# One block for the sequences and the experts, with list scatters rank by rank

### What does this kernel compute?

```python
def _L0_ffn_ref(x, wg, w1, w2, w3, sw1, sw2, sw3):
    ...
    cap = max(1, int(CAP_FACTOR * N * K / E))        # 1280
    w, idx = _gate(xf, wg)                           # top 4 of 32 experts
    fe = idx.reshape(-1)
    oh = jax.nn.one_hot(fe, E, dtype=jnp.int32)
    pos = (jnp.cumsum(oh, axis=0) * oh).sum(-1) - 1
    keep = pos < cap
    dest = jnp.where(keep, fe * cap + pos, E * cap)
    ...
    xe = xp[buf_tok].reshape(E, cap, DIM)
    h = jax.nn.silu(jnp.einsum('ecd,edh->ech', xe, w1)) * jnp.einsum('ecd,edh->ech', xe, w3)
    out = jnp.einsum('ech,ehd->ecd', h, w2) * buf_w.reshape(E, cap, 1)
    y = jnp.zeros((N + 1, DIM), x.dtype).at[buf_tok].add(out.reshape(E * cap, DIM))[:N]
    z = jax.nn.silu(xf @ sw1) * (xf @ sw3) @ sw2
    return (y + z).reshape(shape)

x = _layernorm(x + _L0_attn_ref(x, ...), axis=-1)
x = _layernorm(x + _L0_ffn_ref(x, ...), axis=-1)
```

### Which lines change?

Both parts become one block, and each engine goes from its last sequence straight to its first expert. The expert stage's buffers lie where the sequence stage's were (ATT, QS and KS come first in that memory; ROWS, SEL, IDX and other routing tiles get memory of their own), and waits at the head of each engine's part keep the order. The list scatters of a sequence go rank by rank, rank 3 first, each rank over its four tiles; in the last sequence each rank has its own semaphore. SyncE loads the weights of the first four experts after the last attention product; expert 0's list waits for rank 3 of the last sequence, that of expert 1 for rank 2 too, and so on: expert 0 can only be the smallest of a token's four.

```diff
+        ROWS = pair("ROWS", [P, TILES, ROW])
...
+        IDX = pair("IDX", [P, TILES, TOPK], I32)
         seq_scope = ExitStack()
         place = seq_scope
+        ATT = pair("ATT", [P, 4, TILES * SEQ])
+        QS, KS = pair("QS", [P, NH2, SEQ], BF16), pair("KS", [P, NH2, SEQ], BF16)
...
+        last_sent = [sem(f"last_sent{i}") for i in range(TOPK)]
...
-        seq_block = seq_scope.enter_context(nc.Block())
+        seq_scope.close()
+        place = ctx
+        DEEP, YDEEP = 4, 6
...
+        block = ctx.enter_context(nc.Block())
...
             run_sequences(iteration)          # SyncE
+            sp.wait_ge(pv_done, 4 * NB)
+            def weights(e):
+                for dst, src in ((W1, w1), (W3, w3), (W2, w2)):
+                    sp.dma_start(dst[e % DEEP][:, :], src[e]).then_inc(list_in[e % DEEP], 16)
+            for e in range(DEEP):
+                weights(e)
+            for i in range(2):
+                sp.wait_ge(x2_stored[i], 16 * NB // 2)
+            sp.wait_ge(xT_saved, 16 * NB)
+            sp.wait_ge(rows_sent[0], SENT * (NB // 2))
+            sp.wait_ge(rows_sent[1], SENT * (NB // 2 - 1))
+            for e in range(NE):
+                q = e % DEEP
+                after(sp, out_saved, (e - DEEP) * PER + 3)
+                if e < TOPK:
+                    sp.wait_ge(last_sent[TOPK - 1 - e], 16 * TILES)
+                sp.dma_start(LIST[q][:, :, :], slots_v[e]).then_inc(list_in[q], 16)
+                if e >= DEEP:
+                    weights(e)
...
             def scatter(f, at):               # GpSimd
-                tile, k = divmod(at, TOPK)
+                k, tile = TOPK - 1 - at // TILES, at % TILES
+                sent = last_sent[k] if f.n == NB - 1 else rows_sent[f.par]
...
-                ).then_inc(rows_sent[f.par], 16)
+                ).then_inc(sent, 16)
...
+            pe.wait_ge(pos_ready, NB)         # TensorE, ahead of its first expert
+            pe.wait_ge(lg_ready, NB)
+            pe.wait_ge(x2T_ready, NB)
+            pe.wait_ge(xf_ready, NB)
+            pe.wait_ge(o_saved, 4 * NB)
             transpose(0)
...
-        seq_scope.close()
-        moe_scope = ExitStack()
-        place = moe_scope
...
-        block = moe_scope.enter_context(nc.Block())
-        def _(sp):
-            for i in range(2):
-                sp.wait_ge(rows_sent[i], SENT * NB // 2)
-                sp.wait_ge(x2_stored[i], 16 * NB // 2)
-            sp.wait_ge(xT_saved, 16 * NB)
-            for e in range(NE):
-                q = e % DEEP
-                after(sp, out_saved, (e - DEEP) * PER + 3)
-                sp.dma_start(LIST[q][:, :, :], slots_v[e]).then_inc(list_in[q], 16)
-                for dst, src in ((W1, w1), (W3, w3), (W2, w2)):
-                    sp.dma_start(dst[q][:, :], src[e]).then_inc(list_in[q], 16)
```

More of the change, by code:

```diff
@@ L155, in build @@
         TICK, WARM = sb("TICK", [P, 1]), sb("WARM", [P, TILES])
+        ROWS = pair("ROWS", [P, TILES, ROW])
+        X2T = sb("X2T", [P, SEQ])
+        LG, ML = sb("LG", [P, TILES, NE]), sb("ML", [P, TILES, NE])
+        GM, GM8 = sb("GM", [P, TILES, GROUPS]), sb("GM8", [P, TILES, 8])
+        GR, KG = sb("GR", [P, TILES, GROUPS]), sb("KG", [P, TILES, GROUPS])
+        RMAX, NRMAX = sb("RMAX", [P, TILES]), sb("NRMAX", [P, TILES])
+        M8 = sb("M8", [P, TILES, 8])
+        MR = sb("MR", [P, TILES, NE])
+        SEL = sb("SEL", [P, TILES + 1, NE], BF16)
+        EXWM, ZW = sb("EXWM", [P, 2, TILES, NE]), sb("ZW", [P, 2, TILES])
+        EX, WM = EXWM[:, 0, :, :], EXWM[:, 1, :, :]
+        PB = sb("PB", [P, TILES, NE])
+        CARRY = sb("CARRY", [P, NE])
+        D8 = sb("D8", [P, TILES, 8])
+        IDX = pair("IDX", [P, TILES, TOPK], I32)
         seq_scope = ExitStack()
         place = seq_scope
+        ATT = pair("ATT", [P, 4, TILES * SEQ])
+        QS, KS = pair("QS", [P, NH2, SEQ], BF16), pair("KS", [P, NH2, SEQ], BF16)
         X, X1B, XFB = pair("X", [P, TILES, D]), pair("X1B", [P, TILES, D]), pair("XFB", [P, TILES, D])
@@ L180, in build @@
         H1 = sb("H1", [P, FFC, SEQ])
-        ROWS = pair("ROWS", [P, TILES, ROW])
-        X2T = sb("X2T", [P, SEQ])
-        LG, ML = sb("LG", [P, TILES, NE]), sb("ML", [P, TILES, NE])
-        GM, GM8 = sb("GM", [P, TILES, GROUPS]), sb("GM8", [P, TILES, 8])
-        GR, KG = sb("GR", [P, TILES, GROUPS]), sb("KG", [P, TILES, GROUPS])
-        RMAX, NRMAX = sb("RMAX", [P, TILES]), sb("NRMAX", [P, TILES])
-        M8 = sb("M8", [P, TILES, 8])
-        MR = sb("MR", [P, TILES, NE])
-        SEL = sb("SEL", [P, TILES + 1, NE], BF16)
-        EXWM, ZW = sb("EXWM", [P, 2, TILES, NE]), sb("ZW", [P, 2, TILES])
-        EX, WM = EXWM[:, 0, :, :], EXWM[:, 1, :, :]
-        PB = sb("PB", [P, TILES, NE])
-        CARRY = sb("CARRY", [P, NE])
-        D8 = sb("D8", [P, TILES, 8])
-        IDX = pair("IDX", [P, TILES, TOPK], I32)
         SC = ctx.enter_context(nc.psum_tensor("SC", [P, 4, 512], FP32))
@@ L271, in build, with ring @@
         SENT = 16 * TILES * TOPK
-        seq_block = seq_scope.enter_context(nc.Block())
-        @seq_block.sync
+        seq_scope.close()
+        place = ctx
+        DEEP, YDEEP = 4, 6
+        def ring(name, shape, dt=FP32, n=DEEP):
+            return [sb(f"{name}_{i}", shape, dt) for i in range(n)]
+        W1, W2, W3 = ring("W1", [P, D]), ring("W2", [P, D]), ring("W3", [P, D])
+        LIST, OUTB = ring("LIST", [P, CT, ROW]), ring("OUTB", [P, CT, D])
+        TAKEN, RANK, IDS = ring("TAKEN", [P, CT, NE], FP32, 2), ring("RANK", [P, CT], FP32, 2), ring("IDS", [P, CT], I32)
@@ new lines, in build @@
+        RSUM, WT = ring("RSUM", [P, CT], FP32, 2), ring("WT", [P, CT])
+        XE, SH, HT = pair("XE", [P, SEQ]), pair("SH", [P, SEQ]), pair("HT", [P, SEQ])
+        XSH, X2B = pair("XSH", [P, SEQ]), pair("X2B", [P, TILES, D])
+        ZX = sb("ZX", [P, NB, TILES, D])
+        Y4, RES = ring("Y4", [P, TILES, TOPK, D], FP32, YDEEP), ring("RES", [P, TILES, D], FP32, YDEEP)
+        SUMS = 8
+        FSTATS, FMV = ring("FSTATS", [P, TILES, 6], FP32, SUMS), ring("FMV", [P, TILES, 2], FP32, SUMS)
+        FVE, FRSTD, FSHIFT = (ring(n, [P, TILES], FP32, SUMS) for n in ("FVE", "FRSTD", "FSHIFT"))
@@ new lines, in build @@
+        list_in = [sem(f"list_in{i}") for i in range(DEEP)]
+        shared_in = [sem("shared_in0"), sem("shared_in1")]
+        scattered = [sem(f"scattered{i}") for i in range(DEEP)]
+        (tr_done, xe_ready, h_done, silu_done, ht_ready, ffn_done, out_saved, taken_ready, rank_ready, ids_ready) = (
+            sem(n) for n in ("tr_done", "xe_ready", "h_done", "silu_done", "ht_ready", "ffn_done", "out_saved",
+                             "taken_ready", "rank_ready", "ids_ready"))
+        rsum_ready, wt_ready = sem("rsum_ready"), sem("wt_ready")
@@ new lines, in build @@
+        y_in = [sem(f"y_in{i}") for i in range(YDEEP)]
+        out_stored = [sem(f"out_stored{i}") for i in range(YDEEP)]
+        (high_ready, low_ready, four_ready, total_done, fstats_done, faggr_done, feps_added, frstd_ready, shift_ready, res_ready) = (
+            sem(n) for n in ("high_ready", "low_ready", "four_ready", "total_done", "fstats_done", "faggr_done", "feps_added",
+                             "frstd_ready", "shift_ready", "res_ready"))
+        SHARED = -1
+        CHUNKS = []
@@ new lines, in build @@
+        for e in range(NE):
+            CHUNKS += [(e, 0, 4), (e, 4, 4), (e, 8, 2), (SHARED, 2 * (e % 2), 2)]
+        PER = len(CHUNKS) // NE
+        NCH = len(CHUNKS)
+        OWN = [k for k, ch in enumerate(CHUNKS) if ch[0] != SHARED]
+        LISTED, SCATTERED = 16 * 4, 16 * CT
+        T_BANK, H1_BANK = [SC[:, 0, :], SC[:, 1, :]], [SC[:, 2, :], SC[:, 3, :]]
+        H3_BANK, OUT_BANK = [LA[:, :], LB[:, :]], [LC[:, :], O[:, :]]
+        SUM_BANK = [*T_BANK, *H1_BANK, *H3_BANK, *OUT_BANK]
@@ L276, in _ @@
+        block = ctx.enter_context(nc.Block())
+        @block.sync
         def _(sp):
@@ L317, in _ @@
             run_sequences(iteration)
-        @seq_block.gpsimd
+            sp.wait_ge(pv_done, 4 * NB)
[9 more added lines that the diff above has]
+            sp.wait_ge(rows_sent[1], SENT * (NB // 2 - 1))
+            for e in range(NE):
+                q = e % DEEP
[5 more added lines that the diff above has]
+                    weights(e)
+                if e % 2 == 0:
+                    p = e // 2
+                    after(sp, out_saved, (p - 2) * 2 * PER + 2 * PER)
+                    sp.dma_start(XSH[p % 2][:, :], xT[p]).then_inc(shared_in[p % 2], 16)
+                    sp.dma_start(X2B[p % 2][:, :, :], x2_v[p]).then_inc(shared_in[p % 2], 16)
+            for q in range(DEEP):
+                sp.wait_ge(scattered[q], SCATTERED * NE // DEEP)
+            for b in range(NB):
+                after(sp, total_done, b - YDEEP + 1)
+                sp.dma_start(Y4[b % YDEEP][:, :, :, :], y4_v[b]).then_inc(y_in[b % YDEEP], 16)
+        @block.gpsimd
         def _(pool):
@@ L424, in _, with rstd @@
```

(275 more changed lines are left out.)

2 lines of the change are left out of this document (removed).

### What did one profiled run look like?

The page is one execution under the profiler, slowest core; times in us unless marked ns, Lnnn a source line. Parts: engine busy times, 40 slices in busy tenths (PEclk is TensorE's granted clock), DMA queues, the critical chain, the costliest instruction groups (busy, mean ns, idle before and its releaser), DMA issues. The chain is left out here.

```text
span 1285.2 us, 23309 instructions
## 1 busy us (share of the span) xinstructions
PE 962.3 (75%) x7728; PEld 575.4 (45%) x7728; DVE 719.5 (56%) x2725; ACT 504.1 (39%) x820; POOL 814.2 (63%) x900
## 2 busy tenths in 40 slices
PE   2668888888888888888889620998886887784054
PEld 1334454444444544454435420776665665663011
DVE  5455775677677676776677430554434443442087
ACT  1245544555555545554554200432332222231025
POOL 3213345756676667666765675577777777777687
PEclk9989998899999999999999765998998989897588
DMA  3566766843444245424442123866464456431296
GB/s 76 145 183 193 210 168 177 209 126 97 136 142 137 85 141 151 134 90 133 138 128 90 58 74 105 227 185 185 140 187 151 134 157 186 135 100 54 70 388 242
DMA packets 232228, 188.43 MB, mean 147 GB/s; under 512 B 19888, under 2 KB 210480, under 8 KB 232112
## 3 DMA queue, kind: packets, MB, share of 16 engines
q1 hardware_dynamic: 124336, 96.91, 25.7%
q10 hardware_dynamic: 85248, 47.79, 13.2%
q0 software_dynamic: 22528, 42.24, 10.0%
HBM read 63.59 MB, written 98.11 MB: 126 GB/s over the span
## 5 line engine op out<-in xcount | busy, mean ns | idle before, releaser
L1093 POOL DMA_INDIRECT y<-OUTB,IDS x320 | 306.4, 958 | 116.5 <-issue 95.8
L368 POOL DMA_INDIRECT slots<-ROWS,IDX x256 | 252.8, 988 | 78.7 <-issue 78.7
L902 PE MATMUL O<-ATT,VONE 128*9 128x512 f32 (+3 forms) x2048 | 179.4, 446 | 21.1 <-ACT ATT L718 20.1
L493 DVE SCALAR_TENSOR_TENSOR ATT<-SC,CAUSAL 128x512 f32<-128x512 f32 x256 | 164.3, 683 | 51.2 <-PE SC L870 43.3
L715 ACT ACTIVATE ATT<-SC 128x1024 f32<-128x1024 f32 x128 | 131.1, 1024 | 125.3 <-PE SC L870 124.6
L349 POOL TENSOR_TENSOR VE<-MV,EPS 128x4 f32<-128x4 f32 x64 | 12.9, 201 | 222.6 <-DVE MV L470 222.3
L870 PE MATMUL SC<-QS,KS 64*128 64x128 bf16 (+1 forms) x2048 | 129.1, 237 | 30.8 <-DMA KS<-KP 24.7
L1131 ACT ACTIVATE SH<-SC 128x256 f32<-128x256 f32 (+1 forms) x128 | 62.8, 490 | 204.1 <-PE LA L1254 150.9
L870 PEld LDWEIGHTS SC<-QS,KS 64*128 64x128 bf16 x2048 | 59.3, 96 | 127.8 <-issue 62.8
L1262 PE MATMUL LC<-W,HT 128*128 128x128 f32 x384 | 62.8, 307 | 56.7 <-DVE HT L1189 56.7
L1262 PEld LDWEIGHTS LC<-W,HT 128*128 128x128 f32 x384 | 59.0, 216 | 78.2 <-DVE HT L1189 68.0
(11 more groups left out here) (188 smaller groups left out, 1848.7 us busy)
## 6 DMA issues: line engine op xcount, KB each, us to landing
LIST<-slots SPq DMA_DIRECT2D x32, 810.0 KB
slots<-FILL ACTq DMA_DIRECT2D x64, 324.0 KB, 4.2
y<-FILL ACTq DMA_DIRECT2D x32, 512.0 KB, 3.8
Y<-y SPq DMA_DIRECT2D x16, 1024.0 KB, 11.8
QS<-QP SPq DMA_DIRECT2D x96, 128.0 KB
KS<-KP SPq DMA_DIRECT2D x96, 128.0 KB
W<-in_w_dram SPq DMA_DIRECT2D x96, 64.0 KB
slots<-FILL ACTq DMA_DIRECT2D x32, 162.0 KB
```

The source lines that it names most:

```text
L368: pool.indirect_dma_start(out=slots[:, :], out_offset=bass.IndirectOffsetOnAxis(ap=IDX[f.par][:, tile, k:k + 1], axis=0), in_=ROWS[f.par][ ...
L493: last = nc.vector.scalar_tensor_tensor(out=att_diagonal(hg, side, h), in0=SC[:, 2 * (s % 2) + side, :].rearrange("p (k q) -> p k q", k=TI ...
L902: last = nc.tensor.matmul(O[32 * i:32 * i + DH + 1, key * P:SEQ], VONE[b.par][:, key, 4 * hg + i, :], att, start=key == 0, stop=key == 2)
L1093: pool.indirect_dma_start(out=y4[:, :], out_offset=bass.IndirectOffsetOnAxis(ap=IDS[q][:, tile:tile + 1], axis=0), in_=OUTB[q][:, tile, :] ...
```

### How long did it take before?

| what | before |
|---|---|
| median of 3 runs | 1285.75 us |
| profiled execution: its own time / span | 1286.95 / 1285.2 us |
| busy PE / DVE / ACT / POOL | 75 / 56 / 39 / 63% of the span |
| POOL, indirect DMAs into y (L1093) | 320, 306.4 us busy |
| POOL, indirect DMAs into the lists (L368) | 256, 252.8 us busy |

### Faster or slower?

Faster: a run takes 1.1% less time than it did.

The kernel with the change takes 1272.01 us (median of 4 runs, 1269.5 to 1276.47) against 1286.66 us for the kernel before, run beside it: a ratio of 0.9889 with a 95% interval of 0.9859 to 0.9920, 1.1% faster.

A forecast was written before the change was run, and what follows sets the result against it. The prediction took GpSimd's issue of indirect DMAs as the bound. The terms 776.5 + 4.1 + 5.6 + 10.5, less 1 to 2 us, put the first y scatter 16.6 us earlier, giving 1269.2 us, range 1265.5 to 1273.5.

The forecast's parts named there:

- What bounds the kernel: Expert stage: GpSimd's issue of 320 y scatters, 1.26 us apart; moving the first moves the last and the closing stage equally.
- The size of the shift: Between list scatters and expert stage: the first y scatter comes at 795.3 instead of 811.87, 16.6 us earlier.
- The two terms that should shrink by 1 to 2 us together: Before the first y scatter: block end (within 4.1 us) and list load with weights (5.6 us) lose 1 to 2 us.
- The sequences and the closing stage keep their work.: Stages before and after the expert stage: their work stays as before; no size was given.
- bounds of the gain: Whole kernel: the gain read from the profile rows lies between 15.2 and 19.0 us.
- the hand-over: From the last list scatter to the first y scatter: the first expert's fill runs under list scatters, 16.6 us gained.
- the sum: First y scatter: 776.5 + 4.1 + 5.6 + 10.5 gives 796.7, less 1 to 2 us, put at 795.3.
- The way to a slower kernel: List scatters: rank order slows each of 256 by 0.1 us, costing 25.6 us, near 1295 us; slower by over 0.2%: 0.03.

### Why was the prediction right, and which terms were off?

The main cause of the gain is the overlap. GpSimd issues 320 scatters into y at 1.26 us each, and nothing between the first and the last of them changed (402.75 us before, 403.00 after). Before, it stood still for 19.2 us between its last list scatter and its first y scatter, while the first expert's list was loaded and its first chunk computed. Because expert 0 can only be a token's smallest list position, its list is complete after the four scatters of rank 3. The load now starts under the other twelve, which hides 15.2 us of that fill (12 scatters at 1.26 us); the fill itself became 1.5 us shorter, mostly by the end of the block that is gone. So the first y scatter follows 3.5 us after the last list scatter started instead of 20.2. With one block and early weights, but with all lists waiting for all scatters, the kernel kept only a ratio of 0.9985 (about 2 us); with the rank order alone in two blocks it kept none (1.0001). Only both together gave 0.9889, and 0.9881 when the change was run again.

- **What bounds the kernel.** It was forecast that GpSimd's issue carries any shift of the first y scatter to the end. It did: the last y scatter and the closing stage moved with the first, within 0.3 us. GpSimd didn't starve on later lists either: of 3.4 us of waiting for output tiles, 2.5 are the wait for the first one.
- **The size of the shift.** It was forecast as 16.6 us (20.2 us from the last list scatter to the first y scatter, down to 3.6). Two traces of the changed program show 16.7 and 16.8 (20.17 to 3.46 and to 3.40).
- **The two terms that should shrink by 1 to 2 us together.** The forecast was that the end of the block, gone from the step before the list load, and the weights, loaded earlier, take 1 to 2 us from the way to the first y scatter. Their sum was right (1.5 us), but all of it came from the first. The step from scatter to list load fell from 4.06 to 2.40 us, since it is now the landing of one scatter and not the end of a block. The load did not get shorter: 5.58 us before, 5.75 and 5.94 after, although the weights had gone ahead. They did help: with the weights put back behind each list the load took 7.01 us. So something new in the change costs about what the early weights save. The likely reason is the traffic of the list scatters that now run beside the load, since with early weights and no list scatter beside it the load took 4.90 us; but that was seen in kernels that differ in more than this, and is argued rather than shown. The Trainium skill, "DMA: Bandwidth & Descriptors", section "Issuing engines are not separate DMA queues", says that transfers of all engines run on the same 16 DMA engines and interleave; 4.90 against 5.75 and 5.94 us is in line with it.
- **"The sequences and the closing stage keep their work."** The work stayed, the time did not: in the traced execution of the change the sequences ended 5.8 us later. The traces put that on TensorE's granted clock. Steady sequences at a clock of 1.00 take 42.1 us in the kernel before, in the change and with the rank order alone; those at a mean of 0.96 take 43.7 us in the change, with the rank order alone and in the one block without the overlap. The change itself, run again, ended its sequences at 794.7 us where the first trace had 797.5. The prediction had no term for this.
- **The time came within the range by its width.** The forecast was 1269.2 us, and 1272.0 was measured, 2.8 us more. 0.9 us of that is the kernel before, which took 1286.66 us beside the change where the forecast started from 1285.75. The other 1.9 us is gain that was missing: the medians give 14.7 us (14.2 when the change was run again), less than the 15.2 to 19.0 that the prediction gave as bounds of the gain. The stated range for the time, 1265.5 to 1273.5, was wider than these bounds; the second median, 1273.55 us, lies at its very edge. So the hand-over was forecast well, and the sum held in spite of a term that it lacked.
- **What stays open.** The medians give 14 to 15 us where the traces give 16.7 us at the hand-over. Both intervals (0.9859 to 0.9920, 0.9844 to 0.9918) hold 16.7 us, a ratio of 0.987. Executions of the kernel before alone differ by 10 us on one chip, and its only trace has none of the steady sequences at 0.96 that the traces of the change have, so whether the change costs a microsecond or two in the sequences can't be told from these runs.
- **The way to a slower kernel** was that the rank order slows every list scatter. Their mean was 988 ns before and after, and the order alone gave a ratio of 1.0001 (0.9983 to 1.0020).

### What carries over to other kernels?

When one engine issues work at a fixed rate through two stages, look at its idle time between them: here it went straight to the end, and was won back by finding the part of the second stage that needs only some of the first's last pieces, and by ordering those pieces first. Merging the stages into one block gives little by itself; it is the condition for the overlap, and both halves have to be there. Before a difference of a few microseconds in one trace is put down to a change, compare the granted clock stretch by stretch, and trace the same program twice.

### What did the runs show of the hardware that was not expected?

TensorE's granted clock fell to its lower level (1.2 of 2.4 GHz) for short stretches in the middle of sequences that repeat the same work every 42.1 us, in some sequences and not in others. In the first trace of the change it was 0.62 on the mean from 592 to 596 us, and 1.00 in the same place before. The timelines of TensorE, the change first and then the kernel before, at the same point of the same sequence:

```profile
590.70 0.40 PE L1090 MATMUL SC<-QS,KS 64*128 64x128 bf16 x8 [1.40 <-DMA KS<-KP]
591.23 1.54 PE L1122 MATMUL O<-ATT,VONE 128*9 128x512 f32 x8
592.69 2.08 PE L1069 MATMUL LA<-WV,NORMT_C 128*128 128x128 f32 x8
```

```profile
588.77 0.40 PE L870 MATMUL SC<-QS,KS 64*128 64x128 bf16 x8 [1.19 <-DMA KS<-KP]
589.50 1.05 PE L902 MATMUL O<-ATT,VONE 128*9 128x512 f32 x8 [0.34 <-ACT ATT L718]
590.48 1.16 PE L849 MATMUL LA<-WV,NORMT_C 128*128 128x128 f32 x8
```

The same eight matmuls took 2.08 instead of 1.16 us. Just before, TensorE had waited for a DMA in both traces, 1.40 us where the clock fell and 1.19 us where it did not. The length of that wait isn't what decides: together with the gap before the next product TensorE idled 1.53 us in both. In the sequence that starts near 271 us it was the other way round: the change waited 1.28 us and its clock fell (0.59 on the mean from 294 to 298 us), and the kernel before waited 1.42 us and kept 1.00, again with 1.53 us of idle time in all. The change first, then the kernel before:

```profile
293.71 0.40 PE L1090 MATMUL SC<-QS,KS 64*128 64x128 bf16 x8 [1.28 <-DMA KS<-KP]
```

```profile
293.83 0.40 PE L870 MATMUL SC<-QS,KS 64*128 64x128 bf16 x8 [1.42 <-DMA KS<-KP]
```

What does decide stays open. The Trainium skill, "TensorE: Matmul & The Clock Gate", Part 1 on the clock gate, says of the start of a kernel that the number of matmuls at the low clock varies from run to run. Here the same kind of variation shows in the middle of a kernel: one trace of the change has two steady sequences at 0.96, the other has one.

The length of the first chunk goes with the clock too. After the 25.6 us in which TensorE waited for the first list, the chunk began at the lower level (0.50) and took 10.5 us at a mean of 0.72. With the first weights loaded behind each list again, the clock rose sooner, and the same 41 matmuls took 9.65 us at 0.78.

The end of a block is cheap in this kernel: from the start of the last list scatter to the first list load it took 4.06 us with it and 2.42 us without, so the drain of all engines and the new start cost about 1.6 us. The rank order alone, also in two blocks, took 4.05 us, and the other programs in one block 2.40 to 2.41 us.
